# Two feed-forward passes around an attention: a new order for the routing steps, the first down products and the last output tiles

### What does this kernel compute?

```python
def ffn(h, W_q, keys, down_embed, up_embed, gate_w, up_w, down_w):
    queries = (h @ W_q).reshape(2, n, 64)
    routing = einsum('tnd,tdk->tnk', queries, keys)
    (sx, sy), (ix, iy) = top_k(routing, 8)
    scores, pk = top_k(all sums sx + sy, 8)
    indices = the pairs ix * 64 + iy, taken at pk
    ew = silu(einsum('nh,nkh->nk', h, down_embed[indices])) * softmax(scores)
    experts = einsum('nk,nkh->nh', ew, up_embed[indices])
    return silu(h @ gate_w) * (h @ up_w) @ down_w + experts

x = x + 0.5 * ffn(layernorm(x))
x = x + attention(layernorm(x))      # 16 heads of 16, with low-rank updates of the weights
x = x + 0.5 * ffn(layernorm(x))
```

### Which lines change?

Six things move. ScalarE does a unit's two routing exponentials after the unit's other work instead of before its rounding. In the first pass the down product of unit 0 stands ahead of the turn that follows unit 2, and the low part of unit 0 ahead of a normalization. The last blend of the first chunk, on VectorE, and its clip, on GpSimd, stand ahead of unit 7 instead of behind it. At the end of the second pass the last down product signals after each half; ScalarE copies the first half at once and the second in two pieces. The last chunk is then turned tile by tile, each tile in a PSUM bank of its own, and added tile by tile. Its store is four transfers instead of one.

```diff
+        LAST_BLEND_AT = FT - 1
+        def last_bank(tt):
+            return (mix_ps, up_ps)[tt // 2][:, tt % 2, :]
...
-                for c in range(CHUNKS):
+                for c in range(CHUNKS - 1):
                     sp.wait_ge(x_updated, (c + 1) * CT)
...
+                for t in range((CHUNKS - 1) * CT, TILES):
+                    sp.wait_ge(x_updated, t + 1)
+                    sp.dma_start(out_tiles[:, t, :], x_sb[:, t, :]).then_inc(stored, 16)
...
-            def down(u):
+            def down(u, halves=range(KT)):
...
-                for k in range(KT):
+                for k in halves:
...
-                out.then_inc(down_done, 1)
+                out.then_inc(down_done if k == KT - 1 else first_half_done, 1)
...
+            def turn_last(tt):
+                pe.wait_ge(last_copied, 2 + tt // 2)
+                for k in range(KT):
+                    turned = pe.transpose(last_bank(tt)[:, k * P:(k + 1) * P], out_rows[:, k, tt * P:(tt + 1) * P],
+                                          ident[:, :])
+                turned.then_inc(last_turned, 1)
...
+                if first and u == DOWN_LAG:
+                    down(0)
                 if u in TURN_AT:
                     turn(TURN_AT[u])
...
-                if DOWN_LAG <= u < UNITS_ALL - DOWNS_BEHIND:
+                if DOWN_LAG + first <= u < UNITS_ALL - DOWNS_BEHIND:
...
+                for u in range(UNITS_ALL - DOWN_LAG - DOWNS_BEHIND, UNITS_ALL - 1):
+                    down(u)
+                for k in range(KT):
+                    down(UNITS_ALL - 1, (k,))
+                for tt in range(CT):
+                    turn_last(tt)
...
                 gate_tanh(u)
...
-                if step_beside(u, (2, 4)) is not None:
-                    route_exps(*step_beside(u, (2, 4)))
                 if u:
                     round_hidden(u - 1)
...
                 if u % UNITS == 1 and u > UNITS:
                     copy_out(u // UNITS - 1)
+                if step_beside(u, (2, 4)) is not None:
+                    route_exps(*step_beside(u, (2, 4)))
...
+                act.wait_ge(first_half_done, 1)
+                act.wait_ge(out_turned, CHUNKS - 1)
+                act.activation(out_rows[:, 0, :], out_ps[:, 0, :], ACT.Copy).then_inc(last_copied, 1)
+                act.wait_ge(down_done, UNITS_ALL)
+                for i in range(2):
+                    at = slice(i * DIM, (i + 1) * DIM)
+                    act.activation(out_rows[:, 1, at], out_ps[:, 1, at], ACT.Copy).then_inc(last_copied, 1)
...
             for u in range(UNITS_ALL):
+                if u == LAST_BLEND_AT:
+                    clip(0, 1)
...
-                if step_beside(u, (6, 7)) is not None:
+                if step_beside(u, (6, 7)) is not None and u != LAST_BLEND_AT:
                     clip(*step_beside(u, (6, 7)))
...
             for u in range(UNITS_ALL):
+                if u == LAST_BLEND_AT:
+                    blend(0, 1)
                 unit(u)
+                if u:
+                    low_part(u - 1)
                 if first and u < 2:
                     normalize(EARLY_PAIRS + u)
-                if u:
-                    low_part(u - 1)
...
+                for tt in range(CT):
+                    t = (CHUNKS - 1) * CT + tt
+                    v.wait_ge(last_turned, tt + 1)
+                    v.scalar_tensor_tensor(out=x_sb[:, t, :], in0=last_bank(tt)[:, 0:DIM], scalar=0.25,
+                                           in1=x_sb[:, t, :], op0=ALU.mult, op1=ALU.add).then_inc(x_updated, 1)
```

More of the change, by code:

```diff
@@ L454, in ffn_block @@
         down_done = sem("down_done")
+        first_half_done, last_copied, last_turned = sem("first_half_done"), sem("last_copied"), sem("last_turned")
         out_copied, out_turned, x_updated, stored = sem("out_copied"), sem("out_turned"), sem("x_updated"), sem("stored")
@@ L540, in _ @@
                                  ).then_inc(stored, 16)
-                sp.wait_ge(stored, CHUNKS * 16)
+                for t in range((CHUNKS - 1) * CT, TILES):
+                    sp.wait_ge(x_updated, t + 1)
+                    sp.dma_start(out_tiles[:, t, :], x_sb[:, t, :]).then_inc(stored, 16)
+                sp.wait_ge(stored, (CHUNKS - 1 + CT) * 16)
         @block.tensor
@@ L729, in _ @@
                     proj.product_on_tensor(pe, m, up_ps[:, m, :])
-            for u in range(UNITS_ALL - DOWN_LAG - DOWNS_BEHIND, UNITS_ALL):
-                down(u)
             if first:
+                for u in range(UNITS_ALL - DOWN_LAG, UNITS_ALL):
+                    down(u)
                 pe.wait_ge(gated_done, UNITS_ALL)
@@ L735, in _ @@
                     proj.product_on_tensor(pe, m, gate_ps[:, m - 2, :])
-            turn_out(CHUNKS - 1)
+                turn_out(CHUNKS - 1)
+            else:
+                for u in range(UNITS_ALL - DOWN_LAG - DOWNS_BEHIND, UNITS_ALL - 1):
+                    down(u)
+                for k in range(KT):
+                    down(UNITS_ALL - 1, (k,))
+                for tt in range(CT):
+                    turn_last(tt)
         @block.scalar
@@ L839, in _ @@
                 proj.round_on_scalar(act, 1, up_ps[:, 1, :])
-            copy_out(CHUNKS - 1)
+            if first:
+                copy_out(CHUNKS - 1)
+            else:
+                act.wait_ge(first_half_done, 1)
[5 more added lines that the diff above has]
+                    act.activation(out_rows[:, 1, at], out_ps[:, 1, at], ACT.Copy).then_inc(last_copied, 1)
             if first:
@@ L1117, in _ @@
                     c, i = step_beside(u, (0, 1, 2, 3, 4, 5, 6, 7))
-                    ROUTING[i](c)
+                    if u != LAST_BLEND_AT:
+                        ROUTING[i](c)
                 if first and LORA_AT <= u < LORA_AT + 3:
@@ L1126, in _ @@
                     proj.low_on_vector(v, m, (up_ps, gate_ps)[m // 2][:, m % 2, :])
-            update(CHUNKS - 1)
+            if first:
+                update(CHUNKS - 1)
+            else:
+                for tt in range(CT):
[3 more added lines that the diff above has]
+                                           in1=x_sb[:, t, :], op0=ALU.mult, op1=ALU.add).then_inc(x_updated, 1)
 SLOTS = 4
```

### What does the profiler show before the change?

One profiled execution on the slowest core, in us unless ns is written; L12 is line 12 of the kernel. 1 busy time (PEld: TensorE's weight loads), 2 busy tenths in 40 slices (PEclk: granted clock), 3 DMA queues, 4 the chain that ended last, 5 costly groups with the idle time before them and its releaser, 6 DMA issues.

```text
span 813.1 us, 14436 instructions
## 1 busy us (share of the span) xinstructions
PE 789.6 (97%) x5424; PEld 536.0 (66%) x5424; DVE 660.0 (81%) x1225; ACT 471.5 (58%) x928; POOL 153.1 (19%) x183
## 2 busy tenths in 40 slices
PE   5999999999999999999999999999999999999997
PEld 5778888887876544444444444444487788888885
DVE  5888788687779999999999999994178886776854
ACT  4544243332442599899998999999864343333422
POOL 1651202021111033332222222211100211020200
PEclk9999999999999999999999999999999999999999
DMA  8119000000040332223333222411000000000000
GB/s 284 40 40 380 34 1 2 1 0 1 1 78 14 61 61 41 40 41 92 92 92 93 40 43 45 138 54 68 2 1 0 1 2 27 0 27 1 2 25 27
DMA packets 18597, 40.45 MB, mean 50 GB/s; under 512 B 4640, under 2 KB 12128, under 8 KB 16480
## 3 DMA queue, kind: packets, MB, share of 16 engines
q1 hardware_dynamic: 18336, 39.14, 18.5%
q10 hardware_dynamic: 192, 0.39, 0.2%
HBM read 16.29 MB, written 10.49 MB: 33 GB/s over the span
## 4 chain that ended last, share of the span: by engine, by line
PE 89%; DVE 5%; issue 2%; POOL 1%; ACT 1%; DMA 1%; SPq 0%; ACTq 0%; DVEq 0%; POOLq 0%
PE front_ps L1514 17%; PE front_ps L1497 12%; PE max_ps L1457 9%; PE ffn_out_ps L650 5%; PE ffn_out_ps L652 5%; PE ffn_out_ps L651 5%; PE ffn_gate_ps L48 5%; PE ffn_gate_ps L50 5%; PE ffn_gate_ps L49 5%; PE ffn_up_ps L48 3%; PE ffn_up_ps L50 3%; PE ffn_up_ps L49 3%; PE ffn_mix_ps L634 2%; PE ffn_up_ps L379 1%; PE front_ps L1483 1%
## 5 line engine op out<-in xcount | busy, mean ns | idle before, releaser
L1667 DVE TENSOR_REDUCE maxima<-max_ps 128x1 f32<-128x512 f32 (+1 forms) x384 | 303.3, 860 | 6.3 <-PE max_ps L1457 5.7
L1605 ACT ACTIVATE probs<-front_ps 128x512 f32<-128x512 f32 x512 | 267.1, 598 | 27.2 <-PE front_ps L1497 22.8
L766 ACT ACTIVATE ffn_tanh<-ffn_gate_ps 128x512 f32<-128x512 f32 x96 | 57.4, 598 | 208.8 <-PE ffn_gate_ps L50 208.7
L1514 PE MATMUL front_ps<-probs,values 128*32 128x256 f32 x2048 | 150.1, 388 | 0.5 <-ACT probs L1605 0.4
L1001 DVE SCALAR_TENSOR_TENSOR ffn_gated<-ffn_tanh,ffn_gate_ps 128x512 f32<-128x512 f32 x96 | 65.8, 685 | 73.5 <-ACT ffn_tanh L766 73.4
L1514 PEld LDWEIGHTS front_ps<-probs,values 128*32 128x32 f32 x2048 | 47.0, 108 | 68.2 <-issue 55.8
L1415 POOL TENSOR_TENSOR inverse_sum<-turned,minus_one 128x16 f32<-128x16 f32 x15 | 43.7, 2915 | 241.6 <-ACT turned L1617 241.6
L1457 PE MATMUL max_ps<-ffn_xlo,ffn_xhi 48*128 48x512 f32 x256 | 87.3, 437 | 0.0
L1497 PE MATMUL front_ps<-q_stack,k_stack 49*128 49x512 f32 x256 | 86.6, 436 | 0.7 <-ACT attn_out L1223 0.7
L1497 PE MATMUL front_ps<-ffn_xhi,ffn_xlo 49*128 49x512 f32 x256 | 85.4, 444 | 0.0
L1457 PE MATMUL max_ps<-k_stack,q_stack 48*128 48x512 f32 x256 | 83.4, 447 | 0.0
(11 more groups left out here) (186 smaller groups left out, 1254.4 us busy)
## 6 DMA issues: line engine op xcount, KB each, us to landing
split_weights<-block SPq DMA_DIRECT2D x8, 1024.0 KB, 10.3
block<-split_weights SPq DMA_DIRECT2D x8, 1024.0 KB, 4.9
q_stack<-block SPq DMA_DIRECT2D x48, 64.0 KB, 2.3
ffn_xhi<-block SPq DMA_DIRECT2D x48, 64.0 KB, 2.3
ffn_xlo<-block SPq DMA_DIRECT2D x48, 64.0 KB, 2.3
k_stack<-block SPq DMA_DIRECT2D x42, 64.0 KB, 2.3
x_sb<-in_x SPq DMA_DIRECT2D x4, 512.0 KB, 6.5
out<-x_sb SPq DMA_DIRECT2D x4, 512.0 KB, 2.9
```

Source lines behind the costliest of these rows:

```text
L1514: mm = pe.matmul(mixed_ps[strip:strip + STRIP, at:at + HALF // 2], values[g % SLOTS][:, kt, j, :], probs[:, (g * KEY_TILES + kt) % PROBS, ...
L1605: act.activation(probs[:, tile % PROBS, j, half * HALF:(half + 1) * HALF], score_ps[:, n % RING, :], ACT.Exp, scale=SCORE_SCALE).then_inc( ...
L1667: v.reduce_max(maxima[:, g % 2, m // 2, m % 2, heads], max_ps[:, m % 2, heads, :], axis=AXIS_X).then_inc(unit_max, 1)
```

### What were the times without the change?

| | before |
|---|---|
| timed runs, median | 817.91 us |
| profiled execution, its own time | 814.88 us |
| its span | 813.1 us |
| TensorE matmuls busy | 789.6 us, 97% |
| VectorE busy | 660.0 us, 81% |
| ScalarE busy | 471.5 us, 58% |
| GpSimd busy | 153.1 us, 19% |
| mean granted TensorE clock | 0.999 |
| copies of 64 KB (SBUF to SBUF), issue to landing | 2.3 us |
| stores of the output, 512 KB each, issue to landing | 2.9 us |

### What happened to the run time?

The kernel now needs 0.71% less time.

| | before | after |
|---|---|---|
| timed runs, median (first comparison) | 818.17 us, 4 runs | 811.42 us, 4 runs |
| ratio of the times, 95% interval | | 0.9929 [0.9907, 0.9951] |
| a second comparison of the same two kernels, median | 817.43 us, 11 runs | 812.58 us, 6 runs |
| its ratio, 95% interval | | 0.9934 [0.9918, 0.9951] |
| profiled execution, its own time and span | 814.88, 813.1 us | 809.31, 807.5 us |

The kernel became faster, by 0.7% in the first comparison and 0.66% in the second. The granted clock must be read beside the times: of 38 timed runs of the kernel before, in the second comparison and beside the experiments, 36 had a mean granted clock of 0.992 to 0.995, while four of the ten of the kernel after had 0.999 or 1.000. At like clock the two differ by less than the medians.

What follows compares the result with a forecast made beforehand. TensorE, busy 97% of the span, was taken as the bound: 2.0 us in the first pass, 0.60 in the second (2.6 so far) and 1.8 in the tail sum to 4.4 of 817.91, so 813.5 us, range 811.7 to 815.4.

Steps and rivals of the forecast that it cites:

- the moved blend: Last blend and clip ahead of unit 7: TensorE's waits for the clipped mix go, 1.33 us first pass, 0.60 second.
- the first down products: First feed-forward pass: earlier low part and downs, exponentials later; 0.7 us for these gaps together, same delay met at third low part.
- the forecast 4.4: Whole kernel: sum of the expected savings, 4.4 us of 817.91, giving 813.5 us.
- the tail: After the last matmuls: earlier copy, tile by tile turns and updates, 128 KB stores; 1.8 us less.
- The fear on the other side: Both passes: unit 7's products behind 1.4 us of blending delay TensorE, four stores cost the tail; about 820 us, slower 0.04.
- VectorE's gain: First pass: VectorE gains only its own idle 0.68 us, spent on high parts ScalarE had put behind the exponentials.
- The store: End of the tail: a 128 KB store should save another 0.5 us; transfers land in 2.3 at 64 KB, 2.9 at 512.
- The four issues: Tail: four store issues of about 0.4 us each follow the updates with little delay.
- the stated range: Time of the whole kernel: 811.7 to 815.4 us expected; chance 0.83 for faster.

### Why was the prediction right, and where its sizes were off?

The main cause is what was forecast: waiting that was taken from TensorE's path and a shorter tail. Put into the kernel before one by one, the new tail measured 2.1 us less (ratio 0.9974), the moved blend and clip 2.7 us less (0.9967), and the three changes of order at the first down products 1.1 us less (0.9987); where the granted clocks are alike it is 1.9, 2.7 and 0.4 to 0.7 us. The traces of the kernels before and after, compared between the same instructions, size the three at 2.10, 2.08 and 0.30 us, together 4.48 of the forecast 4.4. That the sums lie so close is partly luck: the first down products were taken 0.4 us too high, the tail 0.3 and the moved blend 0.15 too low.

**The moved blend: right, with a small price that was not counted.** The forecast took the two waits for the clipped mix at their idle times, 1.33 and 0.60 us. With the blend and clip ahead of unit 7, the stretch up to the first mix transposes shrank by 1.49 us in the first pass and 0.74 in the second, about 0.15 more each. Products that do not wait start 0.23 us apart while each record is 0.39 us long (57.47, 57.70 and 57.93 in the trace after); a wait loses this overlap of 0.16 us as well, and the idle time does not hold it. The fear on the other side was that the delayed low part of unit 6 would stop TensorE behind the transposes. In the first pass it did, for a little: the low part took 1.24 us beside a GpSimd split (0.69 for the next one), ended at 58.81 us, and its down product started at 58.96, as soon after it as a down product that waits; from the transposes to the attention the kernel after took 179.20 us where the one before took 179.05. So 1.34 us are left in the first pass. In the second the low part came 1.5 us ahead of its reader.

**The first down products: right direction, the size 0.7 us was wrong.** The step that failed was that VectorE's gain is its own idle time of 0.68 us. That idle time did go, and the first low part with the normalization beside it became 0.61 us shorter (1.21 + 1.66 us before, 0.68 + 1.58 after). But two later steps of VectorE became longer while GpSimd was splitting weights: a normalization took 1.24 us where it had taken 0.73, and the pair sums 0.83 where they had taken 0.29. 0.68 + 0.61 - 0.51 - 0.54 is 0.24 us, and the third down product came 0.30 us earlier. With that GpSimd split, and so the ones behind it, held back until VectorE's third low part was done, both steps, and a third beside them, were short (0.73, 0.29 and 0.42 us), and the third down product came 1.62 us earlier still. So GpSimd's timing set what VectorE could gain, although 0.90 us of this came back at the low part behind the moved blend. In the trace before, the split beside that normalization had waited 1.01 us for a rounding on ScalarE that stood behind the exponentials, and it ended at 38.08 us, just as the normalization began (38.07); with the rounding ahead of the exponentials GpSimd went on without that wait, into VectorE's step. The forecast counted VectorE's steps as if their lengths were fixed. The Trainium skill, "SBUF — State Buffer", section "Who interferes with whom", says that a VectorE instruction with two SBUF inputs contends with a GpSimd instruction that reads SBUF and that whichever is second is blocked; the pair sums, 0.29 us alone and 0.83 where they began at 38.18 behind a GpSimd subtraction that began at 38.12, agree with it.

**The tail: right, 1.8 us forecast and 2.10 measured.** The store was sized between two rows of other transfers, 2.3 us at 64 KB and 2.9 at 512. The small stores landed in 1.8 us, and the kernel with one store in place of four ended 0.71 us later, where 0.5 was forecast. The four issues, 1.81 us one after the other, started behind the first update and ran on 0.85 us past the last one (805.71 against 804.86 us), so they delayed the last store by some 0.4 us and did not give the gain back.

**The time itself.** From the base of 817.91 us the forecast came to 813.5; the two medians were 811.42 and 812.58 us, the first 0.3 us below the stated range. The traces' 4.48 us do not explain all of that. Two things that the forecast left out differ between runs of one and the same kernel: the start of the run, where the first gate product came at 21.00 and 21.58 us in two traces of the kernel after (21.92 in the one trace before, 21.03 to 21.71 in the five with parts or variants of the change), and the granted clock, at which 0.993 or 1.000 are some 4 us apart for the same kernel (814.72 and 813.52 us against 809.31 to 810.86). At like clock the kernels differ by 4.4 to 4.8 us. The kernel after had a clock of 0.999 or more in 4 runs of 10, the kernel before in 1 of 38. Were the odds the same for both, counting gives so uneven a split about once in 200 times (an estimate), so the change may have a share in it; the gain would then be larger than 4.5 us by a way that nobody forecast. Of the kernels with one part alone, 3 of 12 runs with the changes of order had such a clock, 1 of 10 with the moved blend, none of 11 with the tail; of the kernel after with one store 1 of 4, with the split held back none of 4. Why the clocks differ is open.

### What carries over to other kernels?

Where one engine bounds the kernel, list its waits with the step that ended each; a step whose inputs are ready can be put ahead of work that nobody waits for yet. The wait goes in full only if the delayed work still lands before its own reader, so look at that slack first, and see whether another engine will lengthen the delayed step. Waits that share one late producer are one wait: when an earlier one is removed, the next takes its place, and only what the producer itself gains counts. Add up the lengths of VectorE's steps beside GpSimd's with care, since they are not constants. In a tail, overlap the last copy with the last matmuls, and finish and store tile by tile.

### What did the runs show of the hardware?

The granted clock fell for one short stretch in some runs and not in others. With the three changes of order alone, the windows show (stretch, TensorE busy and instructions, granted clock, DMA share, GB/s):

```profile
272.00:274.00 2.00, 1.31 (x11) 1.00 0.60 100
274.00:276.00 2.00, 2.00 (x7) 0.85 0.60 98
276.00:278.00 2.00, 2.00 (x12) 0.50 0.61 100
278.00:280.00 2.00, 2.00 (x16) 0.50 0.19 31
280.00:285.00 5.00, 5.00 (x36) 0.50 0.63 106
285.00:290.00 5.00, 5.00 (x52) 0.94 0.28 48
```

For about 10 us, from before 276 to after 285, TensorE ran at the lower of its two levels, 1.2 GHz, and at 2.4 GHz before and after. Ahead of the fall it had been idle for 0.69 us between 272 and 274. All eight traces have this idle time ahead of the same product of the attention, and the clock fell behind it in four of them; in the kernel before it stayed at 1.00. So the idle time is not the whole cause, and what else decides it was not tried. In the four profiled executions with a mean clock of 0.993 to 0.996, this stretch, about 7 us long in the other three, is what lowers the mean.

Early in the run the same group of eight 128x128 matmuls took 1.87 us at 17.66 in the trace before and 1.06 us at 17.12 in that of the kernel after, both with a granted clock of 1.00 in the windows, so that column does not show this difference. From TensorE's first turns (13.16 before, 12.94 after) to the first gate product 0.70 of the 0.92 us of the earlier start are found, in this group and its neighbours; the other 0.22 lie ahead of the first turns, behind the loads of x.

VectorE's steps stretch by about a half microsecond beside GpSimd's subtractions: 0.29 to 0.83 us, 0.42 to 0.95 and 0.73 to 1.24 for the same three instructions.
